# Transfers of 125 partitions made as 112 and 13, the route stage regrouped, and two weight loads queued later

**Profiler page.** The page is one execution under the profiler, slowest core; times in us unless marked ns, Lnnn a source line. Parts: engine busy times, 40 slices in busy tenths (PEclk is TensorE's granted clock), DMA queues, the critical chain, the costliest instruction groups (busy, mean ns, idle before and its releaser), DMA issues. The chain is left out here.

```text
span 2362.7 us, 34935 instructions
## 1 busy us (share of the span) xinstructions
PE 1993.5 (84%) x12070; PEld 1789.7 (76%) x12070; DVE 1254.7 (53%) x2829; ACT 977.5 (41%) x1865; POOL 392.0 (17%) x458
## 2 busy tenths in 40 slices
PE   3555399738996999999999999649599999977998
PEld 3444299626775989889899898638499999977997
DVE  4555255468872654554555645424466666633433
ACT  4554266414442543343433334212366666642111
POOL 0025533122200000110100101110212112111520
PEclk9777699968998999999999999869799999988999
DMA  4443366454533320321303311141677677646640
GB/s 148 152 123 83 93 196 183 144 156 156 189 131 137 123 106 34 82 57 65 75 28 88 80 36 47 44 137 44 206 237 246 225 242 242 229 152 194 195 152 33
DMA packets 147536, 312.28 MB, mean 132 GB/s; under 512 B 36960, under 2 KB 45696, under 8 KB 147402
## 3 DMA queue, kind: packets, MB, share of 16 engines
q1 hardware_dynamic: 101202, 218.50, 27.8%
q0 software_dynamic: 35040, 59.24, 9.7%
q10 hardware_dynamic: 11160, 32.76, 4.5%
HBM read 210.63 MB, written 99.62 MB: 131 GB/s over the span
## 5 line engine op out<-in xcount | busy, mean ns | idle before, releaser
L77 PE MATMUL ex_gu<-ex_x_hi,ex_w_hi 128*128 128x256 f32 x744 | 210.8, 283 | 3.8 <-issue 3.8
L79 PE MATMUL ex_gu<-ex_x_hi,ex_w_lo 128*128 128x256 f32 x744 | 210.8, 283 | 0.0
L1805 ACT ACTIVATE q_ex<-q_qp,q_minus 128x376 f32<-128x376 f32 x128 | 73.4, 573 | 332.0 <-PE q_qp L79 332.0
L78 PE MATMUL ex_gu<-ex_x_lo,ex_w_hi 128*128 128x256 f32 x744 | 210.1, 282 | 0.0
L1878 DVE SCALAR_TENSOR_TENSOR q_sq<-q_qp,q_more,q_ex 128x376 f32<-128x376 f32 x128 | 77.8, 608 | 242.9 <-ACT q_ex L1808 242.7
L77 PE MATMUL q_qp<-q_x_hi,q_wq_hi 128*128 128x376 f32 x512 | 172.1, 336 | 16.7 <-DMA q_kv_lo<-kv_lo 16.2
L78 PE MATMUL q_qp<-q_x_lo,q_wq_hi 128*128 128x376 f32 x512 | 171.9, 336 | 0.0
L79 PE MATMUL q_qp<-q_x_hi,q_wq_lo 128*128 128x376 f32 x512 | 171.8, 336 | 0.0
L77 PE MATMUL q_wp<-q_wo_hi,q_a_hi 128*125 128x512 f32 x384 | 162.4, 423 | 0.0
L78 PE MATMUL q_wp<-q_wo_lo,q_a_hi 128*125 128x512 f32 x384 | 152.1, 396 | 0.0
L79 PE MATMUL q_wp<-q_wo_hi,q_a_lo 128*125 128x512 f32 x384 | 151.8, 395 | 0.0
(11 more groups left out here) (419 smaller groups left out, 5905.6 us busy)
## 6 DMA issues: line engine op xcount, KB each, us to landing
ex_w_raw<-ffn_w SPq DMA_DIRECT2D x31, 1408.0 KB
ex_w_raw<-ffn_w SPq DMA_DIRECT2D x31, 512.0 KB
y<-ex_y ACTq DMA_DIRECT2D x31, 512.0 KB
tok_y<-te_y SPq DMA_DIRECT2D x27, 512.0 KB
tr_raw<-tok_w ACTq DMA_DIRECT2D x18, 448.0 KB, 8.7
xT_hi<-kv_x_hi SPq DMA_DIRECT2D x8, 752.0 KB
xT_lo<-kv_x_lo SPq DMA_DIRECT2D x8, 752.0 KB
q_x_hi<-xT_hi SPq DMA_DIRECT2D x8, 752.0 KB
```

Of the source, the lines that this page charges most:

```text
L77: eng.matmul(out, w_hi, x_hi, start=first, stop=False)
L78: eng.matmul(out, w_hi, x_lo, start=False, stop=False)
L79: return eng.matmul(out, w_lo, x_hi, start=False, stop=last)
L1805: a.activation(ex[:, z, :], qp[:, z, 0:BN], ACT.Relu, bias=minus[:, h:h + 1], scale=-1.0).then_inc(neg_done, 1)
```

**Old kernel.**

| what | value |
| --- | --- |
| time, median of 3 runs | 2380.23 us (2376.81 to 2383.98) |
| profiled execution, its own time | 2364.36 us |
| its span | 2362.7 us |
| granted TensorE clock, mean | 0.923 |
| PE / DVE / ACT / POOL busy | 84% / 53% / 41% / 17% |
| DMA moved | 312.28 MB, mean 132 GB/s |
| queue of SP / of GpSimd / of ScalarE, share of 16 engines | 27.8% / 9.7% / 4.5% |
| PE busy in 0 to 300 us | 144.9 us |
| PE busy in 480 to 540 us | 24.3 us of 60 |
| PE busy in 1500 to 1600 us | 44.3 us of 100 |
| PE busy in 2100 to 2200 us | 73.2 us of 100 |

**Task.**

```python
def tok(x, ...):
    xk = x.reshape(b, -1, 640)
    nx = _ln(xk, ln_pre_g, ln_pre_b)
    shared = _swiglu(nx, shared_w12, shared_w3)
    probs = jax.nn.softmax(nx @ router_w.T + router_b, -1)
    w, idx = jax.lax.top_k(probs, 2)
    w = w / (jnp.sum(w, -1, keepdims=True) + 1e-20)
    combine = jnp.sum(jax.nn.one_hot(idx, 8) * w[..., None], axis=1)
    gate, val = jnp.split(jnp.einsum('td,efd->tef', nx, experts_w12), 2, axis=-1)
    eo = jnp.einsum('teh,eoh->teo', jax.nn.silu(gate) * val, experts_w3)
    return _ln(shared + jnp.einsum('teo,te->to', eo, combine), ln_post_g, ln_post_b)

def attn(h, ...):     # 16 query heads, 4 key/value heads of 128
    q, k, v = h @ Wq.T + bq, h @ Wk.T + bk, h @ Wv.T + bv
    sq, sk = elu(q) + 1, elu(k) + 1
    kv, k_sum = einsum('bhsd,bhse->bhde', sk, v), sk.sum(axis=2)
    return (sq @ kv / (sq . k_sum + 1e-6)) @ Wo.T

h = tok(x, ...)
h = h + attn(_layernorm(h), ...)
h = h + ffn(_layernorm(h), ...)   # top 2 of 8 experts (width 352), shared expert (width 704) with a sigmoid gate
```

**Modification.** Transfers between memory and 125 partitions on the queues of SP and ScalarE are issued as two, of 112 and of 13 partitions, and the waits for them count 32 where they counted 16. In the route phase the group of sequences 4 and 5 becomes two groups of one; the second choice, the counts and the weights of a group move to the pass before, its ranks and slots to the start of the pass; ScalarE copies the logits ahead of the second weight piece. In the join phase the loads of the key and value weights wait until the first three pairs of gathers have landed. Gathers, the slot writes and all transfers of 128 partitions stay.

```diff
+CUT = 112
...
+def move(eng, to, src, landed):
+
+    eng.dma_start(to[0:CUT], src[0:CUT]).then_inc(landed, 16)
+    eng.dma_start(to[CUT:TP], src[CUT:TP]).then_inc(landed, 16)
...
-    GROUPS = ((0, 1), (2, 3), (4, 5), (6, ), (7, ))
+    GROUPS = ((0, 1), (2, 3), (4, ), (5, ), (6, ), (7, ))
...
-                    sp.wait_ge(xn_out[u % XR], 16 * (u // XR))
-                sp.dma_start(xns[u % XR][:], rows(x_src, u)).then_inc(x_in[u % XR], 16)
+                    sp.wait_ge(xn_out[u % XR], 32 * (u // XR))
+                move(sp, xns[u % XR], rows(x_src, u), x_in[u % XR])
 
             def keep(u):
                 sp.wait_ge(xn_done, (u + 1) * BT)
-                sp.dma_start(rows(xn_d, u), xns[u % XR][:]).then_inc(xn_out[u % XR], 16)
+                move(sp, rows(xn_d, u), xns[u % XR], xn_out[u % XR])
...
-                sp.dma_start(xns[0][:, t, :], x_src[t * TP:(t + 1) * TP, :]).then_inc(first_in[t], 16)
+                move(sp, xns[0][:, t, :], x_src[t * TP:(t + 1) * TP, :], first_in[t])
...
+                for q in ended(b - 2):
+                    ranks(q)
+                if b == 0:
+                    pe.wait_ge(wlo_done, through(1))
+                shared_half(b, 0)
                 if b:
                     token_logits(b - 1)
-                else:
-                    pe.wait_ge(wlo_done, through(1))
-                shared_half(b, 0)
                 transposes(b + 1, 2)
                 if b:
                     down(b - 1)
                 transposes(b + 1, 3)
-                for q in ended(b - 2):
-                    ranks(q)
                 shared_half(b, 1)
                 transposes(b + 1, 4)
                 router_logits(b)
             b = B - 1
+            ranks(GROUP_OF[b - 2])
             token_logits(b - 1)
             shared_half(b, 0)
             router_logits(b)
             down(b - 1)
-            ranks(GROUP_OF[b - 2])
+            ranks(GROUP_OF[b - 1])
...
+                move(act, rows(shared_d, b), acc, acc_out)
...
+                copy_logits(b)
                 split_w(2 * b + 3)
-                copy_logits(b)
...
-                    choose(q, 1)
-                    count(q)
-                    weights(q)
+                    find_slots(q)
                 split_x(b + 1, 1)
                 if ahead:
                     statistics(b + 2, 1)
-                for q in ended(b - 1):
-                    softmax(q)
                 split_x(b + 1, 2)
                 if ahead:
                     statistics(b + 2, 2)
                     variance(b + 2)
+                for q in ended(b - 1):
+                    softmax(q)
                 split_x(b + 1, 3)
                 if ahead:
                     normalise(b + 2)
-                for q in ended(b - 2):
-                    find_slots(q)
                 split_w(2 * b + 2)
                 hidden(b)
+                for q in ended(b - 1):
+                    choose(q, 0)
                 split_x(b + 1, 4)
                 split_h(b)
                 for q in ended(b - 1):
-                    choose(q, 0)
+                    choose(q, 1)
+                    count(q)
+                    weights(q)
                 split_w(2 * b + 3)
...
-                sp.dma_start(h[u % HR][:], rows(shared_d, u)).then_inc(base_in[u % HR], 16)
+                move(sp, h[u % HR], rows(shared_d, u), base_in[u % HR])
 
             def store_h(u):
                 sp.wait_ge(h_done, (u + 1) * BT)
-                sp.dma_start(rows(h_d, u), h[u % HR][:]).then_inc(stored[u % HR], 16)
+                move(sp, rows(h_d, u), h[u % HR], stored[u % HR])
...
+            act.dma_start(bias[:, 0, :], bk.partition_broadcast(2)).then_inc(bias_in, 16)
+            act.dma_start(bias[:, 1, :], bv.partition_broadcast(2)).then_inc(bias_in, 16)
+            for i in range(BT):
+                act.wait_ge(y_in[i], 32)
             act.dma_start(w_raw[:, 0], wk.rearrange("(k p) n -> p k n", p=P)).then_inc(w_in, 16)
             act.dma_start(w_raw[:, 1], wv.rearrange("(k p) n -> p k n", p=P)).then_inc(w_in, 16)
-            act.dma_start(bias[:, 0, :], bk.partition_broadcast(2)).then_inc(bias_in, 16)
-            act.dma_start(bias[:, 1, :], bv.partition_broadcast(2)).then_inc(bias_in, 16)
...
-                sp.dma_start(res[:, b % 2], rows(h_src, b)).then_inc(res_in[b % 2], 16)
+                    sp.wait_ge(xn_out[b % 2], 32 * (b // 2))
+                move(sp, res[:, b % 2], rows(h_src, b), res_in[b % 2])
 
             def store_res(s):
                 sp.wait_ge(res_done, (s + 1) * BT)
-                sp.dma_start(rows(dst, s), res[:, s % 2]).then_inc(stored[s % 2], 16)
+                move(sp, rows(dst, s), res[:, s % 2], stored[s % 2])
 
             def store_xn(s):
                 sp.wait_ge(xn_done, (s + 1) * BT)
-                sp.dma_start(rows(xn_d, s), res[:, s % 2]).then_inc(xn_out[s % 2], 16)
+                move(sp, rows(xn_d, s), res[:, s % 2], xn_out[s % 2])
...
-                sp.dma_start(base[:, o], rows(h_d, ORDER[o])).then_inc(base_in[o], 16)
+                move(sp, base[:, o], rows(h_d, ORDER[o]), base_in[o])
...
-                        sp.dma_start(to[i * TP:(i + 1) * TP, :], base[:, o, t, :]).then_inc(stored, 16)
+                        move(sp, to[i * TP:(i + 1) * TP, :], base[:, o, t, :], stored)
                 else:
                     sp.wait_ge(y2_done, (o + 1) * BT)
-                    sp.dma_start(rows(to, u), base[:, o]).then_inc(stored, 16)
+                    move(sp, rows(to, u), base[:, o], stored)
```

More of the change, by code:

```diff
@@ L293, in _ @@
             for z in range(XR):
-                sp.wait_ge(xn_out[z], 16 * ((B + XR - 1 - z) // XR))
+                sp.wait_ge(xn_out[z], 32 * ((B + XR - 1 - z) // XR))
         @block.gpsimd
@@ L425, in _ @@
             down(b - 1)
-            ranks(GROUP_OF[b - 2])
+            ranks(GROUP_OF[b - 1])
             token_logits(b)
             shared_half(b, 1)
-            ranks(GROUP_OF[b - 1])
             down(b)
@@ L490, in keep @@
                 if b:
-                    act.wait_ge(acc_out, 16 * b)
+                    act.wait_ge(acc_out, 32 * b)
                 else:
@@ L497, in keep @@
                 act.wait_ge(acc_done, (b + 1) * BT)
-                act.dma_start(rows(shared_d, b), acc[:]).then_inc(acc_out, 16)
+                move(act, rows(shared_d, b), acc, acc_out)
             def softmax(q):
@@ L542, in _ @@
             keep(b)
-            act.wait_ge(acc_out, 16 * B)
+            act.wait_ge(acc_out, 32 * B)
         @block.vector
@@ L554, in statistics @@
                 if u == 0:
-                    dve.wait_ge(first_in[t], 16)
+                    dve.wait_ge(first_in[t], 32)
                 elif t == 0:
-                    dve.wait_ge(x_in[u % XR], 16 * (u // XR + (1 if u % XR else 0)))
+                    dve.wait_ge(x_in[u % XR], 32 * (u // XR + (1 if u % XR else 0)))
                 for i in range(NB):
@@ L696, in _ @@
                 for q in ended(b - 1):
-                    choose(q, 0)
+                    choose(q, 1)
+                    count(q)
+                    weights(q)
                 split_w(2 * b + 3)
             b = B - 1
[L700 to L703, removed]
+            one, nil = GROUP_OF[b - 1], GROUP_OF[b]
+            find_slots(GROUP_OF[b - 2])
             softmax(one)
-            find_slots(two)
             choose(one, 0)
@@ L708, in _ @@
             count(one)
+            weights(one)
+            find_slots(one)
             split_w(2 * b + 2)
+            softmax(nil)
             hidden(b)
-            weights(one)
-            softmax(nil)
-            find_slots(one)
             split_h(b)
@@ L847, in _ @@
             for u, z in enumerate(held_h):
-                sp.dma_start(z[:], shared_d[u * BT * TP:(u + 1) * BT * TP, :].rearrange("(t p) d -> p t d", p=TP))\
-                    .then_inc(base_in[u], 16)
+                move(sp, z, shared_d[u * BT * TP:(u + 1) * BT * TP, :].rearrange("(t p) d -> p t d", p=TP), base_in[u])
             for i in range(NS):
@@ L1111, in load_base @@
                 if u >= HR:
-                    sp.wait_ge(stored[u % HR], 16 * (u // HR))
+                    sp.wait_ge(stored[u % HR], 32 * (u // HR))
                     sp.wait_ge(xn_done, (u - HR + 1) * BT)
-                sp.dma_start(h[u % HR][:], rows(shared_d, u)).then_inc(base_in[u % HR], 16)
+                move(sp, h[u % HR], rows(shared_d, u), base_in[u % HR])
             def store_h(u):
                 sp.wait_ge(h_done, (u + 1) * BT)
-                sp.dma_start(rows(h_d, u), h[u % HR][:]).then_inc(stored[u % HR], 16)
+                move(sp, rows(h_d, u), h[u % HR], stored[u % HR])
             def store_x(u):
@@ L1128, in store_kv @@
                 sp.dma_start(kv_lo_d[u], kv_lo[:, u % 2].bitcast(F32)).then_inc(kv_out[u % 2], 16)
-            sp.dma_start(post[:, 0, :], post_g.partition_broadcast(TP)).then_inc(post_in, 16)
```

(29 more changed lines are left out.)

**Predicted.** TensorE was taken as the limit over most of the span, the change acting only where it waits for data. Terms of about 4, 7, 28, 12, 12 and 7 us, together 70 us, gave 2310 us, range 2278 to 2346.

**Effect.** Faster: a run takes 3.7% less time than it did.

The kernel after takes 2293.52 us (median of four runs, 2290.6 to 2296.29) against 2382.11 us for the kernel before beside it (2376.81 to 2390.67): 88.6 us less, a ratio of 0.9625 with a 95% interval of 0.9592 to 0.9657.

The account below looks back on a forecast made before the run.

Parts of the forecast that it names:

- main step: Where TensorE waits for data, 125-partition transfers run on five DMA engines; split into 112 and 13, each takes under half as long.
- End: End of the kernel: the last stores drain while nothing else runs; about 4 us go.
- Start: Start of the kernel: VectorE waits 17.3 us in all for input, mostly the first three tiles; about 7 us go.
- Route: Route phase: ScalarE waits 45.9 us for weight pieces standing behind rows on the five full engines; about 28 us go.
- Slots: End of route phase: GpSimd's last slot write, over 20 us behind the last choice, comes about 12 us sooner.
- Join: Join phase: with 2 MB of weights out of the way, VectorE's gathered rows cost about 12 us less.
- strongest way to the other side: Weight waits come from the two-buffer ring, late key and value weights become join's last wait, issue time grows; about 2392 us.
- Ends of attention and the last phase: Ends of attention and the last phase, where stored rows are waited for: about 7 us go.

**Why the prediction was right, and where a step failed.**

The prediction was 2310 us within 2278 to 2346; the time is 2293.5. Its main step was that a transfer of 125 partitions runs on five of the sixteen DMA engines, and that these five set the pace of the stretches in which TensorE waits. That is the cause of the outcome, and it is shown. With the split alone the kernel took 2299.16 us against 2379.73 us, 80.6 us less, where the whole change gave 88.6 us. With the regrouping, the earlier copy of the logits and the late weight loads, but whole transfers, it took 2371.22 us. With the cut moved from 112 to 115 rows, the number of transfers being the same, it took 2368.42 us: nearly all of the gain was gone, so it is not the second transfer that helps, and the price of issuing it is not what decides. 115 and 125 can be divided by five and by no larger number up to sixteen; 112 can be divided by sixteen.

The Trainium skill says as much in "DMA: Bandwidth & Descriptors", section "Why a DMA increments its semaphore by 16 and not by 1": a transfer from SP or ScalarE runs on the largest number of engines, sixteen at most, that divides the slowest dimension of both sides. The traces agree: during the last stores a share of 0.3 for 125 rows, 0.3 to 0.5 for 115 and 10, and of 0.7 to 0.9 in the three full slices for 112 and 13. The DMA views of these stretches also count packets, first of the kernel before, then with the cut at 115, then of the kernel after:

```profile
DMA packets 392, 0.79 MB, mean 24 GB/s; under 512 B 15, under 2 KB 15, under 8 KB 390
```

```profile
DMA packets 421, 0.78 MB, mean 24 GB/s; under 512 B 45, under 2 KB 45, under 8 KB 420
```

```profile
DMA packets 463, 0.78 MB, mean 27 GB/s; under 512 B 87, under 2 KB 87, under 8 KB 462
```

Each holds the 375 rows of the same three stores. The packets under 512 B are 15, 45 and 87, which is 5, 15 and 29 for a store: five, five and ten, sixteen and thirteen. Read as one closing packet for each engine, this counts the engines directly.

How five engines held the route phase is seen in the DMA view over 80 us of it, in 40 slices (busy tenths, rate), first before and then after:

```profile
DMA  3383333333563333673333365333473333675434
GB/s 128 129 279 135 129 129 128 132 128 130 163 254 129 131 128 129 172 243 127 128 129 130 131 212 205 129 129 131 145 264 127 119 128 128 151 153 92 81 54 90
```

```profile
DMA  4999779209998595079993000798299899998884
GB/s 156 286 268 283 197 243 288 93 33 310 231 322 230 172 300 202 4 238 287 320 255 98 0 1 1 214 197 198 22 270 195 166 268 217 236 116 167 291 315 116
```

Before, the share is 0.3 in 26 of 40 slices, in all but one of them at 119 to 135 GB/s: most of the time a transfer of 125 rows is under way on five engines, and the other eleven have little. After, 28 slices are at 0.7 to 0.9.

The weight pieces that ScalarE splits lie on 128 partitions, and the trace records sixteen completions for each of the eighteen, so each has a part on the five engines. The slow ones are above all those that ScalarE issues right behind its own store of 125 rows: in the first profile of the kernel before these seven landed in 8.6 to 18.1 us and the other eleven in 3.5 to 12.7, in the kernel after the same seven in 4.1 to 9.8. Whether moving that store to another queue would have done as much was not run. Through this wait the transfers reached TensorE: ScalarE copied the logits only behind the weight piece, and TensorE waited for the copies. With the split alone, the order and the ring of two buffers for the pieces being as before, ScalarE's wait for the pieces fell from 45.9 us to 0.4 and TensorE's for the copies from 53.9 us to 13.7.

The table sets out the span by marks, each column one profiled execution, in us; the marks are starts of instructions in the views of single tiles. The kernel before was profiled twice, in executions of 2364.36 and 2378.46 us; the second is near its timed runs, whose median is 2382.11 us.

| from, to | before, first | before, second | split in the route phase | split alone | after |
| --- | --- | --- | --- | --- | --- |
| start to first normalised tile | 19.2 | 18.8 | 14.8 | 14.8 | 15.1 |
| to last transpose of the route phase | 170.8 | 174.0 | 144.9 | 139.6 | 147.4 |
| to last slot write | 66.6 | 70.1 | 60.0 | 57.6 | 45.4 |
| to first gather of the join phase | 208.0 | 209.5 | 209.7 | 210.2 | 210.5 |
| to first query matmul | 291.7 | 292.2 | 291.5 | 288.5 | 283.6 |
| to last router matmul of attention | 787.9 | 793.1 | 795.8 | 787.6 | 788.9 |
| to first matmul of the last phase | 576.5 | 576.7 | 577.7 | 572.0 | 573.5 |
| to its last gate and up matmul | 227.2 | 226.9 | 228.5 | 215.9 | 214.0 |
| to the end | 14.8 | 15.5 | 15.7 | 10.5 | 10.5 |

Point by point, the second profile of before against after:

- End, where the last stores drain, about 4 us forecast: 5.0 us (15.5 to 10.5). Right, though the stores were misread: they do not move 127 to 132 GB/s for some 8 us, but 124 to 132 in five slices of 0.83 us, some 4 us, after three at 65 to 74.
- Start, about 7 us: 3.7 us. VectorE's first tile came at 5.98 us instead of 9.31, but the third only at 11.00 us instead of 14.71, and the statistics need all three. The forecast was nearly twice what came.
- Route, about 28 us by weight pieces that come sooner: 26.6 us in the passes (174.0 to 147.4). The size is right by luck, a compensation. With the split alone it is 34.4 us; the regrouping and the earlier copy of the logits take 7.8 us back. The regrouping puts the ranks at the start of a pass, ahead of most of its matmuls, and TensorE waits there 22.6 us in all for VectorE's counts; with the split alone it waits 13.7 us for the copied logits instead.
- Slots, about 12 us because the group of sequences 4 and 5 is cut in two: from the last transpose to the last slot write 24.7 us went, 12.5 us of it with the split alone and 12.2 us by the regrouping. The mechanism and its size were right, and the split's share was not seen. What the regrouping gives here it mostly loses in the passes: the kernel with the split, the regrouping and the earlier copy, but without the late weight loads, took 2292.62 us, the split alone 2299.16 us in the same series, so the two together are worth 6.5 us.
- Join, about 12 us by the key and value weights out of the way of the gathers: this step failed. The whole phase is 8.6 us shorter (292.2 to 283.6), but 3.7 us of that came with the split alone (288.5), and with the weights put back in front the kernel took 2292.62 us, no longer than the 2293.52 us with them late. In the profiles of these two kernels the phase differs by 4.2 us (287.8 with the weights in front, 283.6 with them late); that the late loads give this is not confirmed by the times, and it is a third of the forecast. The 2 MB have to land before the first projection in any case; queued later, they become the wait (ScalarE 9.0 us), and the first normalised rows come 39.5 us after the first gather with either order. The forecast took the time from VectorE's first wait of the phase and not from the one behind it, though it named just this as part of its strongest way to the other side.
- Ends of attention and the last phase, where stored rows are waited for, about 7 us: 16.1 us, too small. The stretch from the last router matmul of attention to the last phase gained 3.2 us (576.7 to 573.5), and the last phase itself 12.9 us (226.9 to 214.0). That gain lies at its start and not at its end: there loads of 125 rows stood between the weight pieces on SP's own queue.

This start, in the timeline of SP at the start of the last phase, first before and then after (start, us of the issue, instruction), each the first weight piece issued behind a load of 125 rows:

```profile
2117.06 6.53 SPq L2127 DMA_DIRECT2D fb_raw<-ffn_sh  x1
```

```profile
2061.05 0.36 SPq L2132 DMA_DIRECT2D fb_raw<-ffn_sh  x1
```

Before, the issue of that piece took SP 6.53 us; after, 0.36 us. TensorE's wait for the split weights of this phase fell from 13.1 us (first profile) to 2.0.

So 70 us were forecast and 88.6 came. By the marks the forecast terms make 84.7 us; of the rest, attention is 4.2 us shorter in the kernel after, about as much as two executions of the kernel before differ in it, and the experts are 1.0 us longer. The sum was low because the transfers of 125 rows cost more than was forecast behind the last pass of the route phase, where the split gave 12.5 us on top of the 12 of the regrouping, and at the start of the last phase (16.1 us for 7, with the end of attention); this outweighs the start, the route and the join, which gave 8.1 us less than forecast, the join mostly for another reason than the one given.

**What to carry to other kernels.**

Look at the DMA share together with the rate where the kernel waits for data: a share that stays at one low level (here 0.3 at some 130 GB/s) can mean, as it did here, that a few engines carry everything. Then look at what is queued behind such a transfer: here the weight pieces issued right behind a store of 125 rows took up to 18.1 us to land, and up to 9.8 once the rows were split. Before a load is moved behind another, ask whether it is needed at the same moment; if so, the wait only changes its name. A choice made a pass earlier helps the end of a phase, but a wait that it puts at the head of an engine's pass can cost in each pass: here 12.2 us gained at the end stand against 7.8 lost in the passes.

**What was not expected.**

The kernels whose rows lie on five engines seem to spread more from run to run: 2373.34 to 2390.1 us in 19 runs of the kernel before and 2362.56 to 2376.84 in ten with the cut at 115, against 2290.07 to 2295.46 and 2296.98 to 2301.96 in four each of two kernels with the cut at 112. As ranges of 19 and ten runs stand here against ranges of four, this is not shown; four runs with the split in the route phase alone went from 2328.05 to 2340.21. Why attention took 787.9 us in one execution of the kernel before and 793.1 us in another stays open.

The Trainium skill, in "DMA: Bandwidth & Descriptors", section "Rules for kernel authors", advises against two transfers to disjoint halves of the partitions, since both go over all sixteen engines anyway. No run here splits a transfer of 128 rows. Transfers of 125 rows, which reach five engines, are another case: the last stores, alone on the queues, moved at most 132 GB/s in the slices of the view, and split into 112 and 13 up to 297 GB/s.
